# One maximum over up to 1024 keys, and another split of the PSUM banks of the attention

**Profiler page.** The page is one execution under the profiler, slowest core; times in us unless marked ns, Lnnn a source line. Parts: engine busy times, 40 slices in busy tenths (PEclk is TensorE's granted clock), DMA queues, the critical chain, the costliest instruction groups (busy, mean ns, idle before and its releaser), DMA issues.

```text
span 2405.1 us, 43210 instructions; the slowest of 8 cores (2370.0 to 2405.1 us)
## 1 busy us (share of the span) xinstructions
PE 1965.8 (82%) x17056; PEld 1404.6 (58%) x17056; DVE 1034.1 (43%) x1972; ACT 696.5 (29%) x1326; POOL 238.2 (10%) x346
## 2 busy tenths in 40 slices
PE   4939968989779940999799999999996996687780
PEld 3924425874347820599699999999994442233330
DVE  4427169966899710222122222222222444344554
ACT  1404315983248920233233333333331000000000
POOL 0170000000000010001011010111000000011005
PEclk7569989999999965999899999999998998888895
DMA  9249932456015599868876866876845668989798
GB/s 275 91 146 125 107 45 54 90 90 90 1 37 81 99 156 216 248 149 172 204 144 143 172 142 144 171 142 144 174 109 188 216 215 228 338 255 291 226 292 269
DMA packets 192326, 389.70 MB, mean 162 GB/s; under 512 B 53250, under 2 KB 112898, under 8 KB 185090
## 3 DMA queue, kind: packets, MB, share of 16 engines
q0 software_dynamic: 38304, 172.09, 39.7%
q1 hardware_dynamic: 128836, 137.77, 19.2%
q10 hardware_dynamic: 24992, 77.08, 9.1%
HBM read 439.41 MB, written 130.22 MB: 237 GB/s over the span
## 4 chain that ended last, share of the span: by engine, by line
PE 63%; DMA 15%; DVE 11%; SPq 4%; another core or an unknown queue 3%; issue 2%; ACT 1%; POOL 0%; DVEq 0%; ACTq 0%; POOLq 0%
PE pp L627 30%; PE pp L657 9%; DVE cmx L939 7%; DMA hq<-hid_d 7%; PE pp L454 4%; SPq L256 4%; PE pp L533 3%; PE pp L472 2%; PE pp L494 2%; PE pp L520 2%; DMA out<-ya 2%; PE pp L611 2%; DMA yb<-y_d,slots 2%; PE pp L400 2%
## 5 line engine op out<-in xcount | busy, mean ns | idle before, releaser
L627 PE MATMUL pp<-w,xgT 128*128 x6864 | 799.7, 273 | 1.9 <-DVE rs L996 1.9
L627 PEld LDWEIGHTS pp<-w,xgT 128*128 128x128 bf16 x6864 | 654.4, 98 | 71.6 <-issue 2.4
L657 PE MATMUL pp<-w,hq 128*128 x1716 | 401.9, 398 | 117.4 <-DMA hq<-hid_d 95.1
L1006 DVE TENSOR_TENSOR hid<-sil,pp 128x256 bf16<-128x256 f32 (+1 forms) x440 | 182.2, 414 | 635.1 <-ACT sil L743 635.1
L939 DVE TENSOR_REDUCE cmx<-pp 128x1 f32<-128x512 f32 (+3 forms) x640 | 347.3, 599 | 102.3 <-PE pp L497 81.7
L657 PEld LDWEIGHTS pp<-w,hq 128*128 128x128 bf16 x1716 | 172.4, 102 | 346.6 <-issue 166.4
L718 ACT ACTIVATE pt<-pp 128x512 bf16<-128x512 f32 (+3 forms) x640 | 302.9, 535 | 162.4 <-PE pp L536 102.7
L743 ACT ACTIVATE sil<-pp 128x256 f32<-128x256 f32 (+1 forms) x440 | 166.3, 378 | 531.1 <-PE pp L627 530.8
L494 PE MATMUL pp<-ka,qa 128*128 128x512 bf16 (+3 forms) x640 | 225.8, 361 | 47.9 <-DVE cmx L939 33.2
L1032 DVE TENSOR_TENSOR yac<-yac,pp 128x512 f32<-128x512 f32 x234 | 158.6, 687 | 164.7 <-PE pp L657 162.8
L533 PE MATMUL pp<-qa,ka 128*128 128x128 bf16 x2176 | 220.3, 221 | 7.6 <-DMA qa<-mr_d 7.6
(11 more groups left out here) (109 smaller groups left out, 1209.4 us busy)
## 6 DMA issues: line engine op xcount, KB each, us to landing
w<-w_l POOLq DMA_DIRECT2D x176, 512.0 KB, 16.8
w_b<-w_l POOLq DMA_DIRECT2D x44, 1024.0 KB, 13.8
w<-w_b ACTq DMA_DIRECT2D x38, 1024.0 KB, 14.1
hq<-hid_d SPq DMA_DIRECT2D x36, 768.0 KB
hq<-hid_d SPq DMA_DIRECT2D x36, 640.0 KB
hid_d<-hst SPq DMA_DIRECT2D x88, 256.0 KB, 4.8
y_d<-yac ACTq DMA_DIRECT2D x18, 1024.0 KB, 10.7
xg<-zt SPq DMA_DIRECT2D x39, 256.0 KB, 9.2
```

What stands on the lines that cost most here:

```text
L627: r = e.matmul(pp[:, po:po + 256], xgT[:, k * SLOTS + i * 128:k * SLOTS + (i + 1) * 128], w12[c % 2][k][:, bass.ds(v, 256)], start=k == 0, ...
L657: r = e.matmul(pp[:, bank * 512:(bank + 1) * 512], hq[n_quad % 3][:, ho:ho + 128], w3[s % 2][c][:, bass.ds(v, 512)], start=c == 0, stop=c ...
L1006: e.tensor_tensor(hid[n % 4][:].rearrange("p (j s) -> p j s", j=2)[:, 0:w, :], sil[n % 2][:].rearrange("p (j s) -> p j s", j=2)[:, 0:w, :] ...
```

**Old kernel.**

| what | value |
|---|---|
| time, median of 3 runs | 2420.56 us |
| lowest and highest of the 3 | 2418.41 and 2532.65 us |
| the profiled execution's own time | 2406.92 us |
| its span on the slowest core | 2405.1 us |
| TensorE matmuls busy | 1965.8 us (82%) |
| VectorE busy | 1034.1 us (43%) |
| ScalarE busy | 696.5 us (29%) |
| maxima (line 939) | 640 instructions, 347.3 us |
| exponentials (line 718) | 640 instructions, 302.9 us |

**Task.**

```python
xn = _layernorm(x)                                   # x: (8, 2048, 1024)
q, k, v = xn @ Wq.T, xn @ Wk.T, xn @ Wv.T            # 16 heads of 64; q and k rotated
scores = q @ k.T / 8                                 # causal
attn = softmax(scores, axis=-1)
a = (attn @ v) @ Wo.T
gate = xn @ Wg.T                                     # 8 experts, top 2, softmax over the two
f = sum(gate_e * ((silu(xn @ W1_e.T) * (xn @ W2_e.T)) @ W3_e.T) for the two experts e)
out = x + a + f
```

**Patch.** Two neighbouring chunks of 512 keys now lie in two neighbouring PSUM banks and one `reduce_max` reads both, up to 1024 keys. Banks 0 to 3 form two such pairs for first scores; second scores have banks 4 and 5, one chunk each; banks 6 and 7 stay with the products with the values. TensorE signals once per pair, and waits for the maxima once per pair, at its first chunk. A chunk without a partner still takes a pair of banks. The counts of the semaphores follow: 384 maxima in place of 640.

```diff
@@ -65,6 +65,14 @@
     return (ORDER[p] + 4) // 4 if p < NB else 0
 
 
+def n_cw(p):
+    return (ORDER[p] + 8) // 8 if p < NB else 0
+
+
+def chunks_until(p):
+    return sum(NH * n_cw(i) for i in range(p))
+
+
 def groups_until(p, h):
     return sum(NH * n_ch(i) for i in range(p)) + h * n_ch(p)
 
@@ -81,7 +89,7 @@
 
 NPAIRS = HCH * NPAIR
 NUNIT = 8 * NBLK
-CH_HALF = sum(NH * n_ch(q) + 1 for q in range(NB))
+CH_HALF = chunks_until(NB) + NB
 GR_HALF = sum(NH * n_ch(q) for q in range(NB))
 
 
@@ -238,7 +246,7 @@
                     e.wait_ge(p_s2, GR_HALF)
                     e.dma_start(qa[64:66, :], qa[66:68, :]).then_inc(d_qz, 16)
                 for p in range(NB):
-                    e.wait_ge(v_mx, half * CH_HALF + groups_until(p, NH) + n_ch(p + 1) + p + 1)
+                    e.wait_ge(v_mx, half * CH_HALF + chunks_until(p + 1) + n_cw(p + 1) + p + 1)
                     e.dma_start(mr_d[half * NB + p], mrow[:]).then_inc(d_mw, 16)
                     e.wait_ge(d_mw, 16 * (half * NB + p + 1))
                     if half == 1 and p == 0:
@@ -486,24 +494,26 @@
             def scores(p, h, c):
                 nonlocal n1
                 q = ORDER[p]
+                o = (n1 % 2) * 1024
+                if c % 2 == 0 and n1 >= 2:
+                    e.wait_ge(v_mx, n1 - 1)
                 w = min(512, (q + 1) * 128 - c * 512)
                 last = c == n_ch(p) - 1
-                o = (n1 % 3) * 512
-                if n1 >= 3:
-                    e.wait_ge(v_mx, n1 - 2)
-                r = e.matmul(pp[:, o:o + w], qa_ht[:, h, q * 128:(q + 1) * 128],
+                oo = o + (c % 2) * 512
+                r = e.matmul(pp[:, oo:oo + w], qa_ht[:, h, q * 128:(q + 1) * 128],
                              ka_ht[:, h, c * 512:c * 512 + w], start=True, stop=not last)
                 if last:
-                    r = e.matmul(pp[:, o + w - 128:o + w], i128b[:], tri[:, 0:128],
+                    r = e.matmul(pp[:, oo + w - 128:oo + w], i128b[:], tri[:, 0:128],
                                  start=False, stop=True)
-                r.then_inc(p_s1, 1)
-                n1 += 1
+                if last or c % 2 == 1:
+                    r.then_inc(p_s1, 1)
+                    n1 += 1
 
             def max_rows(half, p):
                 nonlocal n1
-                o = (n1 % 3) * 512
+                o = (n1 % 2) * 1024
                 e.wait_ge(v_nm, half * NB + p + 1)
-                e.wait_ge(v_mx, n1 - 2)
+                e.wait_ge(v_mx, n1 - 1)
                 e.transpose(pp[0:8, o:o + 128], nm[:, (p % 4) * 8:(p % 4) * 8 + 8],
                             i128f[:]).then_inc(p_s1, 1)
                 n1 += 1
@@ -525,9 +535,9 @@
             def turned(half, p, h, c):
                 nonlocal n2
                 q = ORDER[p]
-                o = (3 + n2 % 3) * 512
-                if n2 >= 3:
-                    e.wait_ge(a_ex, n2 - 2)
+                o = (4 + n2 % 2) * 512
+                if n2 >= 2:
+                    e.wait_ge(a_ex, n2 - 1)
                 for kb in range(c * 4, min(c * 4 + 4, q + 1)):
                     oo = o + (kb - c * 4) * 128
                     r = e.matmul(pp[:, oo:oo + 128], ka_ht[:, h, kb * 128:(kb + 1) * 128],
@@ -932,21 +942,21 @@
 
             def maxima(p, h):
                 nonlocal n1
-                for c in range(n_ch(p)):
-                    w = min(512, (ORDER[p] + 1) * 128 - c * 512)
-                    o = (n1 % 3) * 512
+                for c in range(n_cw(p)):
+                    w = min(1024, (ORDER[p] + 1) * 128 - c * 1024)
+                    o = (n1 % 2) * 1024
                     e.wait_ge(p_s1, n1 + 1)
                     e.reduce_max(cm_hc[:, p % 4, h, c:c + 1], pp[:, o:o + w], axis=AX.X).then_inc(v_mx, 1)
                     n1 += 1
 
             def neg_max(p):
                 e.wait_ge(v_mx, n1)
-                e.reduce_max(nm[:, (p % 4) * 8:(p % 4) * 8 + 8], cm_hc[:, p % 4, :, 0:n_ch(p)],
+                e.reduce_max(nm[:, (p % 4) * 8:(p % 4) * 8 + 8], cm_hc[:, p % 4, :, 0:n_cw(p)],
                              axis=AX.X, negate=True).then_inc(v_nm, 1)
 
             def max_rows(half, p):
                 nonlocal n1
-                o = (n1 % 3) * 512
+                o = (n1 % 2) * 1024
                 e.wait_ge(p_s1, n1 + 1)
                 if half * NB + p >= 1:
                     e.wait_ge(d_mw, 16 * (half * NB + p))
```

**Forecast.** The prediction took VectorE to bound the attention's first stretch in each half, ScalarE and TensorE the second. Its terms, -10 us for maxima and +6 us for exponentials, gave -4 us: 2416 us, range 2398 to 2437.

**Effect.** Change in run time: +3.5%.

| what | before | after |
|---|---|---|
| median of the runs | 2419.48 us | 2500.41 us |
| ratio to before (95% interval) | 1 | 1.0354 (1.0305 to 1.0403) |
| span of the profiled execution, slowest core | 2405.1 us (core 7) | 2498.1 us (core 2) |
| maxima | 640, 347.3 us busy | 384, 336.4 us busy |
| exponentials | 640, 302.9 us busy | 640, 315.6 us busy |

The kernel became 3.5% slower.

A forecast was written before the change was run, and what follows sets the result against it.

The forecast's parts named there:

- VectorE sets the pace of the first stretch: Attention, 320 to 445 us and its twin 628 to 750: VectorE busy 122.85 of 125 us, first scores wait for maxima.
- I count 10 us: First stretch of both halves: merges save 14 us in all, part lost as TensorE comes to bind, leaving 10.
- A merge of two maxima saves nearer 90 ns than 143: Maxima of the first stretch: about 143 ns of each is fixed, but neighbours overlap; 80 merges per half save 7 us.
- the exponentials lose 0.015 us each: Second-score banks, two in place of three, even out less: 0.015 us on each of 2 x 190 exponentials, about 6 us.
- the two-bank handshake shows in every exponential: Full stretch, 445 to 535 us: 0.1 us times 190 exponentials times 2 halves, +38 less 10, 2449 us; chance 0.05.

**Why the prediction was wrong.**

The forecast was a small gain, 2416 us (2398 to 2437), by 10 us saved in the maxima and 6 us lost in the exponentials. The kernel took 2500.41 us, 1.0354 of before.

The main cause is the pairing of the first-score banks. Below, a step is the time between VectorE's copies of the row maxima of two successive query blocks, with 15 steps in each half of the heads, read on the slowest core of each trace. With the pairs undone and everything else of the bank split kept (four single banks, two for second scores) the kernel ran at 1.0074 of before, and the steps fell by 56 of the 67 us that they had grown.

- **VectorE sets the pace of the first stretch, so fewer and wider maxima shorten it.** Right of the kernel before (13.80 us of work in the 13.9 us of the fourth query block's step). The step that failed is the one that kept VectorE in that role: the sum has no term for the first scores' hand-over, which went from three buffers to two, and so took the refill as hidden. "I count 10 us" saved stood for a loss of 49 us (first eight steps of both halves, changed kernel against four single banks). With three banks of 512 keys one was read while TensorE filled the others. With two pairs, a 1024-wide maximum has to end before its pair is refilled, and turned scores and value products of other blocks stand in the middle of the refill. Where the other pair is short (256 or 640 keys), VectorE runs dry: 14.03 us of work in a step of 21.8. Where it is wide (the sixth to eighth blocks, 768 keys or more, at a granted clock of 0.91 to 1.00) the steps hardly grew: 21.6, 19.9 and 19.4 us against 20.8, 19.7 and 18.5. Putting the two matmuls of a pair back to back, and nothing else in the program, brought the fourth block's step to 16.7 to 17.9 us and the fifth's from 26.3 to 17.7 to 18.6; the granted clock rose with it, to 0.74 to 1.00.
- **The clock, which the prediction did not mention.** TensorE's waits left its granted clock at 0.50 to 0.59, mostly the 1.2 GHz level, through the fourth and fifth blocks' steps, where it had been 0.91 to 1.00. A refill took 1.82 us there and 1.05 us with the waits filled by extra matmuls, at 1.00. That run gave back 31 of the 49 us.
- **A merge of two maxima saves nearer 90 ns than 143.** The mechanism was right, and so was the length of a wide maximum (some 1210 ns forecast, 1215 measured). The saving was less: 64 ns, where the maxima follow one another without a wait (8 of 1024 keys in 9.13 us, 16 of 512 in 9.64).
- **With two banks in place of three the exponentials lose 0.015 us each, about 6 us.** The mechanism was right, and it acts where the prediction put it, in the stretch in which ScalarE and TensorE are both full. With two second-score banks alone the last seven blocks took 90.6 us per half, against 83.7 before on the mean of all cores, so about 14 us for both halves in place of 6. The pairing adds another 4 us per half there (94.5).
- **The kernel ends slower, at 2449 us, if the two-bank handshake shows in every exponential (chance 0.05).** The side was right, the handshake was the wrong one. That of the second scores costs about 14 us; that of the first scores, 56, four times as much.

What stays open: the medians differ by 81 us and the spans of the two traced cores by 93.0 (2405.1 and 2498.1), of which the steps explain 67. After the last copy the one took 1561.0 us and the other 1583.1, but these are different cores, with different sequences: on one of the two cores this time was 1573.6 before and 1583.1 after, on the other 1561.0 and 1567.7, and before the change it lies between 1558.8 and 1577.6 on the eight cores. Ahead of the first copy the traced cores took 322.3 and 328.6 us. The change touches neither stretch, and with one trace of each kernel it can't be said how much of this belongs to it.

**What to carry to other kernels.**

Count buffers by hand-overs, not by banks: four banks read in pairs are two buffers, and the whole refill of one, with all that the program order puts inside it, has to be shorter than the reader's work on the other. When an instruction is made wider, price the refill of the widest buffer against the reading of the narrowest, and issue the writes of one buffer back to back. Where TensorE begins to wait, price its work at the lower of the two clock levels as well, because the waits can bring that level and so lengthen themselves.

**What the hardware showed that was not expected.**

- Extra work made the kernel faster: two to six useless matmuls ahead of a wait raised the granted clock from 0.50 to 1.00 and cut the fifth block's step from 26.3 to 19.9 us.
- The clock is held down by a loop that it is part of: out of the same kind of wait, TensorE's granted clock read 0.83 to 1.00 in every stretch of 10 us from 320 us on before the change, and 0.50 to 0.58 in seven of eight from 320 to 400 us after it.
- Neighbouring maxima overlap. 16 of 512 keys, 677 ns each, took 9.64 us together, not 10.8, so the mean of one instruction (two at 677 against one of 1215 for 1024, so 139 ns) overstates what a merge gives, 64 ns.
